# Scaling the transposed dense sums: from VectorE's two multiplies to four ScalarE copies a half

## The chip, the cores and the metric

One core of a Trainium2 chip runs the whole kernel. The metric is the device time of one execution in microseconds (us). Three runs of the kernel before gave 3901.12, 3915.16 and 3921.72 us; their median is 3915.16 us. Durations of single instructions come from one profiled execution.

## What is computed

The reference is a small language-model tower on 4 x 1024 tokens of width 64. It embeds the tokens, runs a convolution-like attention layer over FFTs, then the layer that matters here, then a plain attention layer and an expert layer (8 experts, top 2 by a router). Cut to the part that the change touches:

```
kv_scores, indices = _pk(x, Wq_pk, pk_keys)       # top 16 of 64 x 64 products of keys, by head, with softmax
ind = indices + offsets[None, None, :, None]
k = jnp.einsum('bnhk,bnhkd->bnhd', kv_scores, keys_table[ind])
v = jnp.einsum('bnhk,bnhkd->bnhd', kv_scores, values_table[ind])
sim = jnp.einsum('bihd,bjhd->bhij', q, k)
attn = jax.nn.softmax(jnp.where(causal, sim, neg), axis=-1)
out = jnp.einsum('bhij,bjhd->bhid', attn, v)
return out.reshape(b, n, HEADS * DIM) @ Wo
```

So each token gets, for each of 8 heads, a key row and a value row of 64 numbers: a softmax-weighted sum over 16 picked rows of two tables of 4096 rows a head.

## The kernel before

Three early stages (embedding, convolution, gate) take some 300 us; then `mixer_stage` runs to the end and holds everything else. It works on 16 head pairs (4 batches x 4 pairs, `PAIRS`), each over 1024 tokens as two halves of 512. Of a pair, one head's sums come the **dense** way and the other head's the **gather** way.

Dense: for each of 32 tiles of 128 table rows and each half, TensorE makes scores `D_ps` (line 1374), ScalarE takes exp into `W` (line 1579), VectorE sets to zero what is below the cut (`mask_dense`, line 1743), and TensorE adds table times weights into `acc` (line 1384). After 32 tiles ScalarE copies `acc`, 64 key and 64 value columns on the partitions by 512 tokens, into `kvT` (line 1586). TensorE transposes `kvT` in four blocks of 128 tokens into the shared PSUM bank `X_ps` (line 1494). These are the sums not yet divided by the sum of weights. The inverse of that sum stands in `zr`, one number for each token, so one for each partition after the transposes. Then `post` (lines 1971 to 1977) multiplies by `zr` and writes keys and values of four blocks into `KV`, with one VectorE operation for the keys and one for the values.

Gather: GpSimd fetches 16 rows a token into `G` (line 1356), ScalarE scales each of them into `GT` (`weigh_rows`, line 1647), and VectorE adds them up (`combine`, line 1969) into the other columns of `KV`.

From `KV` TensorE makes the transposed keys (`KK`, line 1498), the attention scores (`S`, lines 1410 and 1417), the transposed scores (`ST`, lines 1430 and 1434; their exp into `PT` is ScalarE's, line 1603) and the weighted values (line 1396).

The order is written out by hand. Time is cut into 22 slots of 64 positions, and each engine runs through all positions `q` in the same sequence, with semaphores between the engines. Tile `c = q - 64` is applied at position `q` and scored and exponentiated three tiles ahead. A pair's work is spread over three slots, so at each position stages of several pairs meet. Small jobs that need the bank `X_ps` stand in a table (`extra_uses`): the transposes of the first half at position 40 of the slot after the pair's own (`post`, n, 0), those of the second half at position 8 of the slot after that (`post`, n, 1). Each such job waits until the job before it has released the bank (`x_taken`). At a position ScalarE does the exp of tile `c + 3`, rows of `GT` (none where the position leaves a remainder of 0 or 1 by 8), the copy of a finished attention output, the exp of `ST`, then its share of the small job (`take_extra`), then steps of the top-k search (`T`). VectorE does the maxima of the scores, its share of the small job of the position before (so `post` at 41 and 9), steps of `T`, `combine` (where the position leaves 0 by 8) and the mask. At positions 1, 3, 9 and 11 of some slots the expert layer's GELU takes the place of the exp of `ST`; it needs another function table on ScalarE, and the next exp needs the old one back.

Of the kernel before, what the change touches and what calls it, by code (L numbers as in the profile page):

```python
# [15 lines left out]
ALU = mybir.AluOpType  # L16
ACT = mybir.ActivationFunctionType
AX = mybir.AxisListType.X

P = 128  # L20
B, N, D = 4, 1024, 64
# [130 lines left out]
def bc(ap, axis, n):  # L152

    shape = list(ap.shape)
    return ap.unsqueeze(axis).broadcast_to(shape[:axis] + [n] + shape[axis:])
# [885 lines left out]
def cycle_of(t):  # L1041

    b, s = divmod(t - 6, 4)
    stages = [(b - 1, 4)] if s == 0 and 0 < b <= B and route_slot(b - 1) == 3 else []
    return stages + ([(b, s)] if 0 <= b < B else [])
# [60 lines left out]
def piece(use):  # L1106

    kind, _, _, r = use
    if kind == "L1T":
        return r // 8, r % 8, 0, r % 8 == 7  # L1110
    if r < 4:
        return 0, r, r * P, r == 3
    return 1, r - 4, max(r - 8, 0) * P, r == 11
# [16 lines left out]
def mixer_stage(nc, a, st, out):  # L1130

    with ExitStack() as ctx:
        m = Mem(nc, ctx, "mx")
        xnT = st["xnT"]
        cnt = Counts()
# [61 lines left out]
        zr = [m.sb(f"zr{i}", [P, NB]) for i in range(2)]  # L1197
# [6 lines left out]
        KV = [m.sb(f"KVs{i}", [P, NB, 4 * D + 2]) for i in range(2)]  # L1204
# [35 lines left out]
        X_ps = m.ps("X", [P, HALF])  # L1240
# [6 lines left out]
        x_ready = m.sem("x_ready")  # L1247
        x_taken = m.sem("x_taken")
# [33 lines left out]
        block = ctx.enter_context(nc.Block())  # L1282
# [290 lines left out]
        def _(act):  # L1573

            def exp_dense(c):
                act.wait_ge(d_ready, c + 1)
                if c >= TILE_RING:
                    act.wait_ge(applied, c - TILE_RING + 1)
                act.activation(W[c % TILE_RING][:, :], D_ps[c % 3][:, :], ACT.Exp).then_inc(p_done, 1)  # L1579

            def take_acc(c):
                n, half, _ = tile_of(c)
                act.wait_ge(applied, c + 1)
                if n or half:
                    act.wait_ge(x_ready, cnt.x[("post", n, 0) if half else ("post", n - 1, 1)] + 1)
                act.activation(kvT[:, :], acc[:, :], ACT.Copy).then_inc(acc_taken, 1)
# [19 lines left out]
            def take_extra(key):  # L1606
                kind, n = key[0], key[1]
                act.wait_ge(x_ready, cnt.x[key] + 1)
                if kind == "qpk":
                    last = act.activation(qpk[:, :], X_ps[:, :], ACT.Copy)  # L1610
                if kind == "sim":
                    if STEPS * n + key[2] // 2:
                        act.wait_ge(near_ready, STEPS * n + key[2] // 2)
                    blocks = slice(key[2] % 2 * 2, key[2] % 2 * 2 + 2)
                    last = act.activation(S[:, blocks, :, :].rearrange("p e j k -> p (e j k)"), X_ps[:, :], ACT.Copy)
                if kind == "U":
                    src = X_ps[:, :].bitcast(BF16)[0:96, :].rearrange("p (g c) -> p g c", g=4)
                    last = act.activation(U[n % 2][:, :, key[2] * 256:(key[2] + 1) * 256], src, ACT.Copy)
                if kind in ("KK", "QQ"):
                    cols = slice(key[2] * HALF, (key[2] + 1) * HALF)  # L1620
                    for x in range(2):
                        last = act.activation((KT if kind == "KK" else QT)[x][lanes[x], cols], X_ps[lanes[x], :], ACT.Copy,
                                              scale=1.0 if kind == "KK" else ATTN_SCALE)
                if kind == "neg":
                    for x in range(2):
                        last = act.activation(QT[x][bias_row[x], key[2] * HALF:(key[2] + 1) * HALF],
                                              X_ps[bias_row[x], :], ACT.Copy, scale=-1.0)
                if kind in ("l1x", "l2x"):
                    last = act.activation(xT[0:D, key[2] * HALF:(key[2] + 1) * HALF], X_ps[0:D, :], ACT.Copy)
                if kind == "proj":  # L1630
                    half = key[2] % 2
                    dst = (KT1, QT1)[key[2] // 2]
                    last = act.activation(dst[0:D + 1, half * HALF:(half + 1) * HALF], X_ps[0:D + 1, :], ACT.Copy,
                                          scale=(1.0, ATTN_SCALE)[key[2] // 2])
                if kind == "l1neg":
                    last = act.activation(QT1[D:D + 1, key[2] * HALF:(key[2] + 1) * HALF], X_ps[D:D + 1, :],
                                          ACT.Copy, scale=-1.0)
                last.then_inc(x_taken, 1)
# [46 lines left out]
            for q in range(SLOTS * SLOT):  # L1685
                t, p = divmod(q, SLOT)
                if q == CONSTS:
                    act.wait_ge(consts_set, 1)
                c = q - SLOT
                if 0 <= c + 3 < PAIRS * SLOT:  # L1690
                    exp_dense(c + 3)
                if 0 <= c < PAIRS * SLOT and c % TILES == TILES - 1:
                    take_acc(c)
                if 0 <= t - 1 < PAIRS:
                    weigh_rows(t - 1, p // 8, p % 8)
                for use in area_uses(q - 2):
                    if use in cnt.weigh and piece(use)[3]:
                        take_o(use)
                for use in area_uses(q):
                    if use in cnt.prob:  # L1700
                        take_area(use)
                key = cnt.x_at.get((t, p))
                if key is not None and key[0] not in ("post", "Y", "l1y", "l2r"):
                    take_extra(key)
                n, r = divmod(q - 4, SLOT)
                if 0 <= n < PAIRS:
                    T(n, r // 32, r % 32)
                for b, s in cycle_of(t):
                    F(b, s, p)

        @block.vector
        def _(dve):
# [245 lines left out]
            def steps_at(r):  # L1958

                return STEPS_AT.get(r % 32, ())  # L1960
# [7 lines left out]
                both = KV[n % 2][:, k, :].rearrange("p (c d) -> p c d", c=2)[:, :, D:2 * D]  # L1968
                dve.tensor_reduce(both, rows, AX, ALU.add).then_inc(kv_ready, 1)  # L1969

            def post(n, half):
                blocks = slice(4 * half, 4 * half + 4)
                dve.wait_ge(x_ready, cnt.x["post", n, half] + 1)
                kv = X_ps[:, :].rearrange("p (j d) -> p j d", j=4)
                scale = bc(zr[n % 2][:, blocks], 2, D)
                dve.tensor_tensor(KV[n % 2][:, blocks, 0:D], kv[:, :, 0:D], scale, ALU.mult)
                dve.tensor_tensor(KV[n % 2][:, blocks, 2 * D:3 * D], kv[:, :, D:2 * D], scale, ALU.mult).then_inc(x_taken, 1)

            def pair_maxima(uses):
                _, n, _, r = uses[0]  # L1980
                indices = [cnt.area[use] for use in uses]
# [97 lines left out]
            for q in range(SLOTS * SLOT):  # L2079
                t, p = divmod(q, SLOT)  # L2080
                if q == CONSTS:
                    constants()
                uses = area_uses(q - 1)
                if uses and uses[0][0] == "S":
                    pair_maxima(uses)
                elif uses and uses[0] in cnt.scored:
                    experts(uses[0]) if uses[0][0] == "MY" else maxima(uses[0])
                key = cnt.x_at.get(divmod(q - 1, SLOT))
                if key is not None:
                    if key[0] == "post":  # L2090
                        post(key[1], key[2])
                    if key[0] in ("Y", "l1y"):
                        invert_sums(key)
                c = q - SLOT
                masked = []

                def mask_of_position():
                    if 0 <= c + 3 < PAIRS * SLOT and not masked:
                        mask_dense(c + 3)
                        masked.append(c + 3)  # L2100

                n, r = divmod(q - 3, SLOT)
                if 0 <= n < PAIRS:
                    for k in steps_at(r):
                        T(n, r // 32, k, mask_of_position)
                if key is not None and key[0] == "Y":
                    add_heads(key, key[1] // HP, key[3])
                if key is not None and key[0] == "l1y":
                    add_heads(key, key[1], key[2])
                n, r = divmod(q - 8 - SLOT, SLOT)  # L2110
                if 0 <= n < PAIRS and r % 8 == 0:
                    combine(n, r // 8)
                for b, s in cycle_of(t):
                    F(b, s, p)
                mask_of_position()
# [91 lines left out]
```

## Time and profile before

| | before |
|---|---|
| median of three runs | 3915.16 us (3901.12 to 3921.72) |
| the profiled execution | 3914.59 us, span 3912.5 us from first to last instruction |
| TensorE matmuls busy | 2973.6 us, 76% |
| VectorE busy | 2788.6 us, 71% |
| ScalarE busy | 2036.4 us, 52% |
| GpSimd busy | 2049.0 us, 52% |
| mean granted TensorE clock | 0.872 |

Busy shares are averages over 3.9 ms in which the leading engine changes. The chain of work that ended last tells more: it is followed back from the last instruction, at each step to what released it or to the instruction before it on its engine. Groups give, for a line and an operation, busy time, mean duration and idle time just before. The timeline gives start, duration and idle time of single instructions.

### The profile page before, as it was taken

Reading aid. Unit: us, or ns where it says so; the run is one execution under the profiler, and the core shown is the slowest. Engines: PE = TensorE matmul, PEld = TensorE weight load, DVE = VectorE, ACT = ScalarE, POOL = GpSimd, SP = SyncE. Lnnn points to the kernel's source line nnn. Section 1 sums busy time; section 2 is a strip of 40 time slices with the busy share of each in tenths; the row PEclk is TensorE's granted clock in tenths of the full one; section 3 lists DMA queues with packets and bytes.
Section 4 is the critical chain, followed back from the end, with each engine's and each line's share of the span. In section 5 each row is a group of like instructions: output and inputs, shape, how many; then the busy total and the mean of one; then the engine's idle time right before and its main releaser. Section 6 shows DMA issues by size and latency. Waiting matters only on the chain.

```text
span 3912.5 us, 39389 instructions
## 1 busy us (share of the span) xinstructions
PE 2973.6 (76%) x9782; PEld 1383.4 (35%) x9782; DVE 2788.6 (71%) x9999; ACT 2036.4 (52%) x4498; POOL 2049.0 (52%) x2095
## 2 busy tenths in 40 slices
PE   4861657868786867878788878787878778788888
PEld 2440223324333333334343434343333434333443
DVE  7678777777776777776778786777768787864423
ACT  3231555555565555556556665555556655555522
POOL 3011666566566666555665565565656565555300
PEclk8985777989797989989888989898989989888999
DMA  1001121212111111111111111111111111111000
GB/s 37 22 8 51 45 67 44 63 41 60 47 58 47 58 47 54 50 51 50 49 58 44 57 44 60 41 58 46 58 45 52 50 54 49 47 55 42 24 3 3
DMA packets 85626, 179.86 MB, mean 46 GB/s; under 512 B 40177, under 2 KB 41107, under 8 KB 85398
## 3 DMA queue, kind: packets, MB, share of 16 engines
q0 software_dynamic: 66560, 135.40, 12.1%
q1 hardware_dynamic: 18838, 41.94, 3.2%
q8 instruction: 79, 1.29, 0.1%
q14 instruction: 149, 1.22, 0.1%
HBM read 176.15 MB, written 1.05 MB: 45 GB/s over the span
## 4 chain that ended last, share of the span: by engine, by line
PE 36%; DVE 31%; another core or an unknown queue 10%; issue 10%; ACT 6%; DVEq 0%; ACTq 0%
PE mx_acc L1384 10%; DVE mx_W L1743 7%; PE mx_O L1396 6%; PE mx_area L1430 5%; PE mx_D L1374 3%; DVE mx_KVs L1969 3%; ACT mx_GT L1647 2%; DVE mx_mx_part L1987 2%; PE mx_area L1410 2%; PE mx_area L1446 1%; ACT mx_W L1579 1%; PE mx_area L1440 1%; DVE mx_mx L1987 1%; PE mx_X L1514 1%
## 5 line engine op out<-in xcount | busy, mean ns | idle before, releaser
L1356 POOL DMA_INDIRECT mx_G<-in_kv_table,mx_slot_i x2048 | 1995.3, 974 | 1386.1 <-issue 611.3
L1384 PE MATMUL mx_acc<-mx_W,mx_table 128*128 128x512 f32 x2048 | 1170.5, 655 | 0.7 <-issue 0.7
L1743 DVE SCALAR_TENSOR_TENSOR mx_W<-mx_D,mx_W 128x512 f32<-128x512 f32 x1024 | 699.5, 683 | 363.4 <-ACT mx_W L1579 239.1
L1579 ACT ACTIVATE mx_W<-mx_D 128x512 f32<-128x512 f32 x1024 | 607.4, 593 | 573.3 <-remote 290.9
L1647 ACT ACTIVATE mx_GT<-mx_G,mx_slot_w 128x128 f32<-128x128 f32 x2048 | 758.9, 494 | 7.4 <-DVE mx_KVs L1969 2.9
L1374 PE MATMUL mx_D<-mx_U,mx_pick_b 96*128 96x512 bf16 x1024 | 431.4, 421 | 139.3 <-remote 63.1
L1384 PEld LDWEIGHTS mx_acc<-mx_W,mx_table 128*128 128x128 f32 x2048 | 433.8, 213 | 211.4 <-issue 134.3
L1603 ACT ACTIVATE mx_PT<-mx_area 128x512 f32<-128x512 f32 x480 | 246.9, 516 | 445.3 <-PE mx_area L1434 153.3
L1396 PE MATMUL mx_O<-mx_PT,mx_KVs 128*65 128x512 f32 (+3 forms) x768 | 335.7, 520 | 129.1 <-ACT mx_OT L1595 63.9
L1410 PE MATMUL mx_area<-mx_KTa,mx_QTa 64*128 64x512 f32 (+3 forms) x384 | 205.3, 620 | 261.6 <-DVE mx_mx_part L1987 102.1
L1969 DVE TENSOR_REDUCE mx_KVs<-mx_GT 128x128 f32<-128x2048 f32 x128 | 292.0, 2281 | 7.0 <-ACT mx_GT L1647 6.9
L1374 PEld LDWEIGHTS mx_D<-mx_U,mx_pick_b 96*128 96x128 bf16 x1024 | 110.1, 108 | 376.1 <-issue 178.8
L1396 PEld LDWEIGHTS mx_O<-mx_PT,mx_KVs 128*65 128x65 f32 x768 | 103.9, 144 | 346.0 <-issue 279.1
L1410 PEld LDWEIGHTS mx_area<-mx_KTa,mx_QTa 64*128 64x128 f32 x384 | 65.0, 211 | 413.7 <-issue 148.6
L1410 PE MATMUL mx_area<-mx_KTb,mx_QTb 64*128 64x512 f32 (+3 forms) x384 | 209.5, 631 | 0.0
L1430 PE MATMUL mx_area<-mx_QTa,mx_KTa 65*128 65x512 f32 (+3 forms) x384 | 160.0, 498 | 8.6 <-DVE mx_mx_part L1987 6.2
L1430 PE MATMUL mx_area<-mx_QTb,mx_KTb 128*128 128x512 f32 (+3 forms) x384 | 164.9, 513 | 0.0
L1987 DVE TENSOR_REDUCE mx_mx_part<-mx_area 128x2 f32<-128x1024 f32 (+3 forms) x128 | 130.5, 1019 | 39.7 <-remote 25.4
L2010 DVE RECIPROCAL mx_rz<-mx_X 128x4 f32<-128x4 f32 x72 | 13.0, 180 | 194.1 <-remote 104.8
L1770 DVE MAX8 mx_V<-mx_S 128x8 f32<-128x64 f32 x512 | 83.7, 217 | 71.9 <-issue 71.4
L1489 PE MATMUL mx_X<-mx_ident_b,mx_PC 128*96 128x128 bf16 x512 | 50.7, 257 | 98.8 <-DVE st_h L2016 63.5
L1660 ACT ACTIVATE mx_hot<-mx_FI 128x864 uint16<-128x864 uint32 x128 | 116.7, 913 | 16.6 <-DVE mx_row L1922 16.6
(382 smaller groups left out, 4446.7 us busy)
## 6 DMA issues: line engine op xcount, KB each, us to landing
mx_table<-in_kv_dense SPq DMA_DIRECT2D x64, 512.0 KB
mx_G<-in_kv_table,mx_slot_i POOLq DMA_INDIRECT x2048
tz_table<-in_c_dft SPq DMA_DIRECT2D x1, 2048.0 KB
tz_table<-in_c_idft SPq DMA_DIRECT2D x8, 256.0 KB, 2.6
out_h<-mx_xc SPq DMA_DIRECT2D x4, 256.0 KB
mx_G<-in_c_pick SPq DMA_DIRECT2D x1, 528.0 KB
st_h<-in_tok_W,em_ids POOLq DMA_INDIRECT x32
st_keys<-in_pk_keys SPq DMA_DIRECT2D x1, 512.0 KB, 4.4
```

The costliest lines, as they stand in the source:

```text
L1356: pool.indirect_dma_start(G[g % RING][:, r, :], None, a["kv_table"], bass.IndirectOffsetOnAxis(slot_i[n % 2][:, k, r:r + 1], 0))\
L1374: pe.matmul(D_ps[c % 3][:, :], pick_b[:, step, :], U[n % 2][:, ih, cols], start=False, stop=True, skip_group_check=True).then_inc(d_ready, 1)
L1384: pe.matmul(acc[:, :], table[:, tile, :], W[c % TILE_RING][:, :], start=(tile == 0), stop=(tile == TILES - 1)).then_inc(applied, 1)
L1396: pe.matmul(O_ps[0:D + 1, first:HALF], values, PT[k % 4][:, first:HALF], start=(kb == 0), stop=last, skip_group_check=True).then_inc(weigh ...
L1410: last = pe.matmul(area[indices[x] % 2][:, 0:w], QT[x][lanes[x], qb * P:qb * P + P], KT[x][lanes[x], kh * HALF:kh * HALF + w], start=True, ...
L1430: last = pe.matmul(bank[:, first:HALF], KT[x][:, kb * P:kb * P + P], QT[x][:, group * HALF + first:(group + 1) * HALF], start=True, stop=n ...
L1579: act.activation(W[c % TILE_RING][:, :], D_ps[c % 3][:, :], ACT.Exp).then_inc(p_done, 1)
L1603: act.activation(PT[k % 4][:, first:HALF], area[index % 2][:, first:HALF], ACT.Gelu if use[0] == "HID" else ACT.Exp).then_inc(prob_ready, 1)
L1647: last = act.activation(GT[:, :, i], G[g % RING][:, i, :], ACT.Copy, scale=slot_w[n % 2][:, k, i:i + 1])
L1743: dve.scalar_tensor_tensor(W[c % TILE_RING][:, :], D_ps[c % 3][:, :], 0.0, W[c % TILE_RING][:, :], ALU.is_ge, ALU.mult).then_inc(w_done, 1)
L1969: dve.tensor_reduce(both, rows, AX, ALU.add).then_inc(kv_ready, 1)
L1987: dve.tensor_reduce(dst, banks[:, :, 0:w], AX, ALU.max).then_inc(scores_taken, 2)
```

## The change

`post` on VectorE is dropped. In its place ScalarE's `take_extra` does four copies at the position of the transposes itself, one for each block of 128 tokens. Each reads 128 columns of `X_ps` as 2 x 64, writes 64 key and 64 value columns of that block of `KV`, and multiplies by the block's column of `zr` as the per-partition scale. The last of the four releases the bank.

```diff
@@ take_extra, ScalarE
+                if kind == "post":
+                    for j in range(4):
+                        block = 4 * key[2] + j
+                        rows = KV[n % 2][:, block, 0:4 * D].rearrange("p (c d) -> p c d", c=2)[:, :, 0:D]
+                        last = act.activation(rows, X_ps[:, j * P:(j + 1) * P].rearrange("p (c d) -> p c d", c=2),
+                                              ACT.Copy, scale=zr[n % 2][:, block:block + 1])
...
-                if key is not None and key[0] not in ("post", "Y", "l1y", "l2r"):
+                if key is not None and key[0] not in ("Y", "l1y", "l2r"):
                     take_extra(key)
...
-            def post(n, half):
-                blocks = slice(4 * half, 4 * half + 4)
-                dve.wait_ge(x_ready, cnt.x["post", n, half] + 1)
-                kv = X_ps[:, :].rearrange("p (j d) -> p j d", j=4)
-                scale = bc(zr[n % 2][:, blocks], 2, D)
-                dve.tensor_tensor(KV[n % 2][:, blocks, 0:D], kv[:, :, 0:D], scale, ALU.mult)
-                dve.tensor_tensor(KV[n % 2][:, blocks, 2 * D:3 * D], kv[:, :, D:2 * D], scale, ALU.mult).then_inc(x_taken, 1)
...
-                    if key[0] == "post":
-                        post(key[1], key[2])
```

Two excerpts show how the instructions stand. Line numbers of the kernel after differ by some lines: 1653 is what 1647 was, 1749 is 1743, 1769 and 1770 are 1763 and 1764, 1975 is 1969, and 1632 is new.

ScalarE before, at positions 8 to 10 of the first slot in which an expert layer follows (the GELU is the pair of line 1603 between the two table loads):

```order
L1618 ACTIVATE mx_U<-mx_X 96x4x256
L1579 ACTIVATE mx_W<-mx_D 128x512
L1647 ACTIVATE mx_GT<-mx_G,mx_slot_w 128x128 x2
L1579 ACTIVATE mx_W<-mx_D 128x512 x2
L1603 ACT_TABLE_LOAD
L1603 ACTIVATE mx_PT<-mx_area 128x512 x2
L1579 ACT_TABLE_LOAD
L1579 ACTIVATE mx_W<-mx_D 128x512
```

ScalarE after, at the same place:

```order
L1618 ACTIVATE mx_U<-mx_X 96x4x256
L1579 ACTIVATE mx_W<-mx_D 128x512
L1653 ACTIVATE mx_GT<-mx_G,mx_slot_w 128x128 x2
L1579 ACTIVATE mx_W<-mx_D 128x512
L1632 ACTIVATE mx_KVs<-mx_X,mx_zr 128x2x64 x4
L1579 ACTIVATE mx_W<-mx_D 128x512
L1603 ACT_TABLE_LOAD
L1603 ACTIVATE mx_PT<-mx_area 128x512 x2
L1579 ACT_TABLE_LOAD
L1579 ACTIVATE mx_W<-mx_D 128x512
```

The four copies stand between two exps of dense tiles, ahead of the table load; the table loads are as many as before.

VectorE before, at positions 8 and 9 (and likewise 40 and 41) of a slot: the mask, the reduction of the gathered rows, the next mask, the two multiplies, then a step of the top-k search:

```order
L1743 SCALAR_TENSOR_TENSOR mx_W<-mx_D,mx_W 128x512
L1969 TENSOR_REDUCE mx_KVs<-mx_GT 128x2x64
L1743 SCALAR_TENSOR_TENSOR mx_W<-mx_D,mx_W 128x512
L1976 TENSOR_TENSOR mx_KVs<-mx_X,mx_zr 128x4x64
L1977 TENSOR_TENSOR mx_KVs<-mx_X,mx_zr 128x4x64
L1763 MAX_INDEX mx_I<-mx_V,mx_S 128x8
L1764 MATCH_REPLACE mx_S<-mx_V,mx_S 128x64 x2
```

VectorE after, at the same place:

```order
L1749 SCALAR_TENSOR_TENSOR mx_W<-mx_D,mx_W 128x512
L1975 TENSOR_REDUCE mx_KVs<-mx_GT 128x2x64
L1749 SCALAR_TENSOR_TENSOR mx_W<-mx_D,mx_W 128x512
L1769 MAX_INDEX mx_I<-mx_V,mx_S 128x8
L1770 MATCH_REPLACE mx_S<-mx_V,mx_S 128x64 x2
```

The search step follows the mask at once. TensorE's order and the queue of loads are the same in both kernels.

## Rows read from the trace of the kernel before

**Rows 1.** The page: busy time, share of the span, instructions of each engine.
```profile
PE 2973.6 (76%) x9782; PEld 1383.4 (35%) x9782; DVE 2788.6 (71%) x9999; ACT 2036.4 (52%) x4498; POOL 2049.0 (52%) x2095
```

**Rows 2.** The page: the chain that ended last, shares by engine.
```profile
PE 36%; DVE 31%; another core or an unknown queue 10%; issue 10%; ACT 6%; DVEq 0%; ACTq 0%
```

**Rows 3.** Groups by line: count | busy us, mean ns | idle before, its enders.
```profile
L1976 DVE TENSOR_TENSOR mx_KVs<-mx_X,mx_zr 128x256 f32<-128x256 f32 x32 | 13.3, 417 | 3.7 <-remote 2.1 <-PE mx_X L1494 1.4
L1977 DVE TENSOR_TENSOR mx_KVs<-mx_X,mx_zr 128x256 f32<-128x256 f32 x32 | 13.3, 415 | 0.0
```

**Rows 4.** The chain piece by piece (start, us, what): first and last such places.
```profile
512.95 0.43 DVE mx_KVs L1976
513.38 0.33 DVE mx_KVs L1977
...
2988.53 0.33 DVE mx_KVs L1976
2988.86 0.33 DVE mx_KVs L1977
```

**Rows 5.** The chain from 1517.3 to 1521 us, around a pair's first half.
```profile
1518.29 0.44 PE mx_X L1494 x4
```

**Rows 6.** Line 1977: count, ns min/median/max, first and last start; then its waiters.
```profile
L1977 DVE TENSOR_TENSOR mx_KVs<-mx_X,mx_zr x32: 412/415/422, 513.3 to 3714.2; 128x256 f32<-128x256 f32 x32
...
who waited for it (us, times):
```

**Rows 7.** Groups of ScalarE by line and form.
```profile
L1647 ACT ACTIVATE mx_GT<-mx_G,mx_slot_w 128x128 f32<-128x128 f32 x2048 | 758.9, 494 | 7.4 <-DVE mx_KVs L1969 2.9 <-issue 2.4 <-DMA mx_G<-in_kv_table,mx_slot_i 1.6
...
L1603 ACT ACTIVATE mx_PT<-mx_area 128x128 f32<-128x128 f32 x64 | 18.7, 293 | 52.0 <-PE mx_area L1434 25.3 <-remote 22.2 <-issue 4.4
```

**Rows 8.** Timeline: start, us, instruction [idle before]; three copies, then the place at 1518 us.
```profile
1421.13 1.08 ACT L1647 ACTIVATE mx_GT<-mx_G,mx_slot_w 128x128 f32<-128x128 f32 x3
...
1518.13 0.60 PE L1494 MATMUL mx_X<-mx_ident,mx_kvT 128*128 128x128 f32 x4
...
1518.99 0.60 ACT L1579 ACTIVATE mx_W<-mx_D 128x512 f32<-128x512 f32 x1
...
1521.87 0.69 DVE L1743 SCALAR_TENSOR_TENSOR mx_W<-mx_D,mx_W 128x512 f32<-128x512 f32 x1
...
1525.01 1.02 PE L1384 MATMUL mx_acc<-mx_W,mx_table 128*128 128x512 f32 x2
```

**Rows 9.** Timeline at the three places before an expert layer's GELU.
```profile
2250.64 0.60 PE L1494 MATMUL mx_X<-mx_ident,mx_kvT 128*128 128x128 f32 x4
...
2251.49 0.60 ACT L1579 ACTIVATE mx_W<-mx_D 128x512 f32<-128x512 f32 x1 [0.92 <-PE mx_D L1374]
...
3094.77 0.60 PE L1494 MATMUL mx_X<-mx_ident,mx_kvT 128*128 128x128 f32 x4
...
3095.62 0.60 ACT L1579 ACTIVATE mx_W<-mx_D 128x512 f32<-128x512 f32 x1 [0.92 <-PE mx_D L1374]
...
3712.23 0.60 ACT L1603 ACTIVATE mx_PT<-mx_area 128x512 f32<-128x512 f32 x1 [7.94 <-PE mx_area L1451]
```

**Rows 10.** The chain at the first two of these places.
```profile
2252.11 1.13 ACT L1603
...
3096.23 2.30 DVE mx_KVs L1969
...
3098.81 1.28 ACT L1579
```

**Rows 11.** The chain at a place that VectorE leads.
```profile
1417.75 0.30 ACT mx_GT L1647
...
1418.08 2.29 DVE mx_KVs L1969
```

**Rows 12.** Who waited for whom: us in total, times, longest.
```profile
DVE mx_W L1743 <- ACT mx_W L1579: 239.1, 153, 8.8
...
PE mx_D L1374 <- DVE mx_W L1743: 62.1, 24, 33.1
```

## The prediction

> **What bounds the kernel now.** I read the page's busy times first, then its chain of work that ended last, then the groups of the lines that the change touches, and then the stretches around them. No engine is full: TensorE's matmuls are busy for 76% of the span, VectorE 71%, ScalarE 52% [rows 1]. In the chain TensorE has 36% and VectorE 31%, ScalarE only 6% [rows 2]. So the lead changes hands between TensorE and VectorE, and only work on the leader of the moment shortens anything. ScalarE, which is to take the work over, is mostly waiting.
>
> **The part that is removed.** VectorE has 32 operations of line 1976 (13.3 us) and 32 of line 1977 (13.3 us), 26.6 us in all, which is 0.83 us in each of 32 places, two per head pair [rows 3]. If all of it were on the path, 26.6 us would be the most that could come off. But the chain holds these two lines in nine places only: 0.43 and 0.33 us in the first, about as much in the second (609 us), and 0.33 and 0.33 us in each of seven more (812, 1017, 1217, 1421, 2149, 2471 and 2988 us) [rows 4], where the first and the last place stand. That sums to 0.76 + 0.75 + 7 x 0.66 = **6.1 us**. In the other 23 places another engine ends the wait. At 1518 to 1521 us, for instance, the chain runs from matmul to matmul through the transposes of line 1494, and the two multiplies of VectorE just after lie beside it [rows 5]. Nobody waited for line 1977, although it is what releases the shared bank X: the list of its waiters is empty [rows 6]. So an earlier or later release of that bank is costed at nothing; the cover is that the next user of X stands two or more positions further on, and a position lasts (3714.2 - 513.3) / (15.5 x 64) = 3.2 us, since 15.5 slots of 64 positions lie between its first and its last instruction [rows 6]. If that cover were gone, each release would cost up to the 1.4 us that is worked out next.
>
> **The part that is added.** ScalarE gets four copies of 128 columns in each place, 128 in all, each with a scale read from memory. Before holds no such copy from PSUM. The nearest row is line 1647: the same function and size, also with a scale from memory, but from SBUF; one takes 494 ns, and three in a row 1.08 us, so each further one adds (1.08 - 0.494) / 2 = 0.293 us [rows 7, 8]. Four make 0.494 + 3 x 0.293 = **1.38 us**. The price from above is four full durations, 4 x 0.494 = 1.98 us. From below it is the exp of 128 columns from PSUM without such a scale, 293 ns [rows 7], which with the same overlap of 0.2 us gives 0.293 + 3 x 0.093 = 0.57 us. I take 1.38 us, since line 1647 differs in the source alone. In sum ScalarE gets 32 x 1.38 = 44 us more and stands at 53% of the span. The built program has as many table loads as before.
>
> The rows show three such copies overlapping. The Trainium skill (VectorE: DVE Perf Modes, "The TRN2 errata") speaks against small pieces: SBUF-source operations pay a fixed latency per instruction, so many small tiles pay it each time, and 512 elements or more are advised. Paid in full it would be the 1.98 us, and the sum below would be 1.2 us higher; the overlap in the rows makes me stay with 1.38.
>
> **Where the added part can hurt.** ScalarE works in a fixed order. The copies stand at the end of their position (40 or 8 of a slot) and wait for the transposes that TensorE does last in it; behind them is the next dense exp. In front they meet little, since at positions with remainder 0 no row of GT is scaled. Take the place at 1518 us [rows 8]. The transposes end at 1518.13 + 0.60 = 1518.73, so the copies would run to 1520.11, and the exp that now starts at 1518.99 would start 1.1 us late. Counting tiles (it is the 365th exp), VectorE masks that tile at 1521.87, which becomes 1521.04 without the two multiplies, and TensorE applies it at 1525.01. The exp would be over at 1520.7, so nobody is late: three tiles of lead cover the copies. The next position has no GT rows either, and its scores' exp would be late by under a microsecond, while TensorE wants the result two positions on.
>
> The cover is missing where ScalarE itself is on the chain. That is so where expert layers follow: at position 9 ScalarE loads a table, does two GELU and loads the table back, a load of 1.28 us, and the chain runs through it [rows 10]. There are three such places. In the first the transposes end at 2251.24, the copies would hold ScalarE to 2252.62, and the exp that now starts at 2251.49 moves by 1.13 us [rows 9]. In the second they end at 3095.37, and 3095.62 becomes 3096.75: 1.13 us again. In the third ScalarE idles 7.94 us, and the copies go into that gap [rows 9]. So **+2.3 us**; with the price from above it is 2 x 1.73 = 3.5 us, and 5.2 us if the third place paid too.
>
> **The sum.** -6.13 + 2.26 = -3.9 us. The profiled execution took 3914.59 us around its span of 3912.5, and lies 0.6 below the median of 3915.16. So the time is 3914.59 - 3.9 = 3910.7, or **3911 us**, no change that a measurement of this kernel can tell, since 0.5% (19.6 us) is about its resolution.
>
> **Rivals.** (a) The gain is taken up. What VectorE gives back in nine places is lost to the next late thing. In its favour: where VectorE leads at 1421 us, ScalarE's scaling of rows stands in the chain just ahead of VectorE's reduction, so two engines are nearly level there [rows 11]. Against it: TensorE waits for VectorE's masks, 62.1 us in 24 waits [rows 12]. Then only the 2.3 us stay: 3917 us.
>
> (b) ScalarE becomes the gate, and the kernel is slower. The place is the dense exp behind the copies; VectorE's mask of that tile would find it unfinished. VectorE already waits for this exp 153 times, 239.1 us in sum [rows 12]. The price is 1.38 us in each of 32 places, 44 us: 3959 us. It decides from the point at which VectorE reaches the mask less than 1.1 us after the exp's present end and TensorE then has no tile in hand. In the place of [rows 8] VectorE comes 2.3 us after that end and TensorE 5.4, which speaks against it.
>
> (c) VectorE's work counts wherever it stands. It runs some positions behind TensorE, and time saved off the chain could shorten a later wait, such as the maxima that TensorE waits for. All 26.6 us would come off: 3888 us, faster by 0.7%. Against it: TensorE is on the chain beside most of the 23 places, and the saving is gone when VectorE waits next.
>
> (d) The copies hide in the expert places also, because VectorE's reduction of 2.3 us stands beside the table load in the second of them [rows 10]: 3914.59 - 6.13 = 3908 us.
>
> **How the numbers follow.** Chances: the forecast 0.54, (a) 0.28, (b) 0.07, (c) 0.07, (d) 0.04. For the range I take the lowest of the near cases, 3908.5, less the 14.0 us by which the lowest of the three runs lies under their median (3915.16 - 3901.12): 3894. Above, no gain and three expert places at 1.98 us, 3914.59 + 5.9 = 3920.5, plus the 6.6 us by which the highest run lies over the median (3921.72 - 3915.16): 3927. This leaves out (b), (c) and some 0.05 of spread, 0.19 in all. Faster by over 0.5% is (c): 0.07. Slower by over 0.5% is (b): 0.07. Within: 0.86.
>
> **What the profile after would show.** VectorE's busy time falls by about 27 us and ScalarE's rises by about 44 (less if copies from PSUM are cheaper: the group of the new line gives the mean and the busy time). The new line has few or no waiters, and TensorE's rows are the same in number. Around 1421 us the chain passes from the mask straight to the match operations, with no multiply between; at the two expert places the table load starts some 1.1 us later after the transposes than now. The prediction is wrong if VectorE's waits for the dense exp grow by tens of microseconds (b), if TensorE's waits for VectorE shrink by over 15 us (c), or if TensorE then waits for bank X behind the copies.

## The result

The changed kernel takes **3933.55 us** in the median of 15 runs (3903.82 to 3950.11); the kernel before, on the same chips, 3912.44 us (3900.09 to 3930.63, 15 runs). The ratio is 1.0052, with a 95% interval of 1.0031 to 1.0072. It is slower by some 20 us where 4 us less were forecast, and the time lies outside the predicted range.

The profile after is of an execution of 3944.99 us. Its page: busy times, then the chain by engine, against [rows 1, 2].

```profile
PE 2995.0 (76%) x9782; PEld 1392.0 (35%) x9782; DVE 2768.9 (70%) x9935; ACT 2063.5 (52%) x4626; POOL 2045.1 (52%) x2095
...
PE 37%; DVE 28%; another core or an unknown queue 11%; issue 9%; ACT 7%; ACTq 0%; DVEq 0%
```

The change did what it says. VectorE has 64 operations and 19.7 us less, ScalarE 128 copies and 27.1 us more. In these two profiles TensorE, whose instructions are the same, is busy for 21.4 us more, and its mean granted clock is 0.866 where it was 0.872.

The new line, by its source (count, ns min/median/max, then what ScalarE waited for, and who waited for it), and its group (busy us, mean ns):

```profile
L1632 ACT ACTIVATE mx_KVs<-mx_X,mx_zr x128: 356/368/389, 518.3 to 3743.5; 128x128 f32<-128x128 f32 x128
its engine sat idle before it (us, times) until:
  PE mx_X L1494: 15.4, 11
  remote: 9.0, 2
  issue: 2.8, 3
who waited for it (us, times):
```

```profile
L1632 ACT ACTIVATE mx_KVs<-mx_X,mx_zr 128x128 f32<-128x128 f32 x128 | 36.3, 370 | 27.3 <-PE mx_X L1494 15.4 <-remote 9.0 <-issue 2.8
```

Nobody waited for the copies. They hold ScalarE for 36.3 us, and it waits for the transposes another 27.3 us in sum. In the first expert place the timeline (start, us, instruction) shows a place of 1.14 us behind a wait of 0.70 us:

```profile
2275.99 0.60 PE L1494 MATMUL mx_X<-mx_ident,mx_kvT 128*128 128x128 f32 x4
...
2276.62 1.14 ACT L1632 ACTIVATE mx_KVs<-mx_X,mx_zr 128x128 f32<-128x128 f32 x4 [0.70 <-PE mx_X L1494]
2277.64 0.61 ACT L1579 ACTIVATE mx_W<-mx_D 128x512 f32<-128x512 f32 x1
2278.27 1.28 ACT L1603 ACT_TABLE_LOAD   x1
```

Waits grew where the added work has its reader: VectorE's for the dense exp went from 239.1 us [rows 12] to 275.3, while TensorE's for the masks fell from 62.1 to 48.6 (in the list of waits: us in total, times, longest):

```profile
DVE mx_W L1749 <- ACT mx_W L1579: 275.3, 171, 7.4
...
PE mx_D L1374 <- DVE mx_W L1749: 48.6, 15, 33.1
```

That looks like rival (b), ScalarE as the gate. The experiments were made to see whether it is.

### The profile page after: what moved, and what is told of

Read it like the earlier page. It is cut to its first block, busy times and chain, and to the rows that moved or that the text cites. A ratio compares the mean times of both kernels' runs of the same rounds, so it can differ in the third digit from the quotient of the medians.

```text
span 3942.9 us, 39453 instructions
## 1 busy us (share of the span) xinstructions
PE 2995.0 (76%) x9782; PEld 1392.0 (35%) x9782; DVE 2768.9 (70%) x9935; ACT 2063.5 (52%) x4626; POOL 2045.1 (52%) x2095
## 4 chain that ended last, share of the span: by engine, by line
PE 37%; DVE 28%; another core or an unknown queue 11%; issue 9%; ACT 7%; ACTq 0%; DVEq 0%
PE mx_acc L1384 12%; PE mx_O L1396 6%; DVE mx_W L1749 6%; PE mx_area L1430 5%; PE mx_D L1374 4%; ACT mx_GT L1653 3%; DVE mx_KVs L1975 2%; DVE mx_mx_part L1985 2%; ACT mx_W L1579 2%; PE mx_area L1410 2%; DVE mx_mx L1985 1%; PE mx_area L1446 1%; PE mx_area L1440 1%; PE mx_X L1514 1%
## 5 line engine op out<-in xcount | busy, mean ns | idle before, releaser
L1384 PE MATMUL mx_acc<-mx_W,mx_table 128*128 128x512 f32 x2048 | 1182.8, 661 | 0.4 <-issue 0.2
L1749 DVE SCALAR_TENSOR_TENSOR mx_W<-mx_D,mx_W 128x512 f32<-128x512 f32 x1024 | 699.9, 684 | 407.4 <-ACT mx_W L1579 275.3
```

Of the source, the lines that this page charges most:

```text
L1384: pe.matmul(acc[:, :], table[:, tile, :], W[c % TILE_RING][:, :], start=(tile == 0), stop=(tile == TILES - 1)).then_inc(applied, 1)
L1749: dve.scalar_tensor_tensor(W[c % TILE_RING][:, :], D_ps[c % 3][:, :], 0.0, W[c % TILE_RING][:, :], ALU.is_ge, ALU.mult).then_inc(w_done, 1)
```

## The experiments

Every ratio below is against the kernel before on the same chip, 10 to 12 runs (one with 6) against 22 to 35; chips differ by up to 1%, so only ratios are compared. A run's granted clock *c* also tells how long it was at the lower of TensorE's two levels (1.2 GHz, recorded as 0.5; 2.4 GHz is 1.0): 2 x (1 - *c*) x span. "Idle" work or copies are ones whose result nobody reads. "Low" and "full" are the change of the time at either level, means over these runs, with a standard error of 4 to 11 us.

| run | what VectorE and ScalarE do | ratio [95%] | low, us | full, us |
|---|---|---|---|---|
| e1 | second half only on ScalarE | 1.0007 [0.9987, 1.0027] | +18 | -16 |
| e2 | first half only on ScalarE | **1.0040** [1.0023, 1.0057] | +23 | -8 |
| e3 | both, copies one position later | **1.0051** [1.0031, 1.0072] | +44 | -21 |
| e4 | before + idle ScalarE copies at 8 | 0.9999 [0.9979, 1.0019] | +9 | -8 |
| e5 | before + idle ScalarE copies at 40 | 1.0005 [0.9987, 1.0023] | -6 | +7 |
| e6 | first half scaled by nobody | **1.0067** [1.0045, 1.0088] | +33 | -10 |
| e7 | first half on ScalarE, idle work on VectorE | 1.0008 [0.9989, 1.0027] | -14 | +15 |
| e8 | before + idle ScalarE copies at 16 | 1.0004 [0.9979, 1.0028] | -11 | +13 |
| e9 | e6 + idle work on VectorE | 1.0005 [0.9979, 1.0031] | +1 | +4 |
| e10 | second half scaled by nobody | 1.0014 [0.9988, 1.0040] | +7 | 0 |
| e11 | VectorE's work at 41 twice | 0.9987 [0.9957, 1.0016] | 0 | -4 |
| e12 | changed + idle work at 9 and 41 | 0.9978 [0.9952, 1.0005] | -18 | +11 |
| e13 | changed + idle work at 41 | 1.0007 [0.9981, 1.0033] | +15 | -14 |
| e14 | changed + VectorE waits for the copies at 41 | **1.0040** [1.0017, 1.0063] | +19 | -5 |
| e15 | before, mask first at 41 | 1.0003 [0.9980, 1.0025] | -1 | +1 |
| e16 | changed, mask first at 41 | 1.0022 [0.9997, 1.0048] | +18 | -12 |
| e17 | changed + VectorE held at 41 | **1.0064** [1.0033, 1.0096] | +31 | -9 |
| e18 | changed + idle work at 57 | **1.0046** [1.0021, 1.0070] | +28 | -12 |

### Which half, and is it ScalarE's time or its wait?

The first theory (T1) was that ScalarE has no room behind position 8, where GT rows and the copies of `KK` and `QQ` come close together. Its rivals: the wait for the transposes at the head of ScalarE's queue (T2), and another layout of the instructions alone (T3). e1 and e2 take one half each. Here is e2's edit against the kernel before, beside the copies that the change adds to `take_extra`; e1 has 0 and 1 exchanged:

```diff
-                if key is not None and key[0] not in ("post", "Y", "l1y", "l2r"):
+                if key is not None and key[0] not in ("Y", "l1y", "l2r") and (key[0] != "post" or key[2] == 0):
...
-                    if key[0] == "post":
+                    if key[0] == "post" and key[2] == 1:
```

> Only the second half (position 8) is copied by ScalarE; the first half (position 40) stays on VectorE. T1 (ScalarE's dense stretch, positions 10 to 15, has no room for what the copies add at position 8): all of the loss of the full change and half of its gain, ratio 1.004 to 1.008, and a loss at positions 12 to 15 of about 30 us over the 16 slots. T3 (any 128 more instructions redraw the core's pauses): half of the loss, about 1.002.

> Only the first half (position 40) is copied by ScalarE; the second (position 8) stays on VectorE. T1: no loss, since positions 41 to 48 have few GT rows and no KK or QQ copies: ratio 0.997 to 1.001. T3 (instructions alone): half of the loss, about 1.002. If the first half carries the loss instead, 1.004 or more, T1 falls.

Measured: the second half costs nothing that can be told (1.0007), the first has the loss (1.0040). T1's place was wrong.

e3 does the copies one position later, behind the next exp, where the transposes have long run (at its own position `post` is left out again):

```diff
+                earlier = cnt.x_at.get(divmod(q - 1, SLOT))
+                if earlier is not None and earlier[0] == "post":
+                    take_extra(earlier)
```

> Both halves by ScalarE, but the four copies stand one position later, right behind the exp of position 9 (or 41): the transposes have long run by then, and ScalarE doesn't wait the 0.70 us for them. T1 (the time of the copies, 1.14 us each place, is what positions 10 to 15 lack): most of the loss stays, ratio 1.003 or more. T2 (the wait at the head of ScalarE's queue is the cost): the loss is gone and the gain on VectorE is left, ratio 0.997 to 1.000.

The group of the copies in e3 (busy us, mean ns, idle before) has 6.7 us of waiting left of 27.3:

```profile
L1632 ACT ACTIVATE mx_KVs<-mx_X,mx_zr 128x128 f32<-128x128 f32 x128 | 36.4, 375 | 6.7 <-PE mx_X L1494 6.7
```

The loss is 1.0051, as in the full change. T2 falls: the wait is nearly gone and the loss is there.

e4, e5 and e8 leave VectorE alone and add copies that nobody reads to ScalarE, at positions 8, 40 and 16:

```diff
+                if p == 8 and 0 <= t - 2 < PAIRS:
+                    for j in range(4):
+                        act.activation(sham[:, 112 * j:112 * j + 112], ident[:, 0:112], ACT.Copy, scale=expert_id[:, j:j + 1])
```

> The kernel before, with nothing moved, and four copies of 112 columns that nobody needs added on ScalarE at position 8 in 16 slots, with a pointer as scale, from SBUF and with no wait: some 1.2 to 1.4 us each place, 20 us in sum. T1: the loss shows without any gain, ratio 1.004 to 1.010, at positions 12 to 15. T2: no loss (nothing is waited for), 0.999 to 1.001. T3 can't be told from T1 by this alone; the same copies at position 16 are to tell it.

> The kernel before with four copies of 112 columns that nobody needs added on ScalarE at position 40 in 16 slots (as in the run at position 8, which cost nothing); VectorE unchanged. T4 (the first half's loss of 14 us comes from the 1.1 to 1.4 us that ScalarE is held at position 40): ratio 1.003 or more. T5 (it comes from what leaves VectorE there): 0.999 to 1.001. T3 (it comes from another layout of the instructions): anything within 1.004, with no tie to the place.

> The kernel before with the four copies of 112 columns that nobody needs on ScalarE at position 16 instead, in the stretch where the topk work is. T4 (only position 40 has no room): 0.999 to 1.001. T3 (any additional instructions move the layout): a loss or gain of up to 0.4% without a reason in the place; with the runs at positions 8 and 40 it gives the spread that layout alone makes.

0.9999, 1.0005 and 1.0004. 64 such copies cost nothing in any of the three places, so ScalarE's time isn't the cause, at position 40 either (T4), and another layout of ScalarE's instructions does not do it. Rival (b) falls with them, though its sign, the longer wait for exp, had appeared. By the source of line 1708 in e4, one such copy from SBUF takes 378 ns:

```profile
L1708 ACT ACTIVATE mx_sham<-mx_ident,mx_expert_id x64: 373/378/389, 605.9 to 3666.8; 128x112 bf16<-128x112 f32 x64
```

### It is the work that left VectorE

What is left is the part that was counted as a gain (T5). e6 takes VectorE's work at position 41 away and gives it to nobody; e7 gives it to ScalarE and leaves idle work on VectorE:

```diff
@@ e6, post
+                if half == 0:
+                    dve.tensor_tensor(KV[n % 2][:, 0, 0:1], kv[:, 0, 0:1], zr[n % 2][:, 0:1], ALU.mult).then_inc(x_taken, 1)
+                    return
@@ e7, post (and the copies of e2)
+                if half == 0:
+                    for x in range(2):
+                        dve.tensor_tensor(sham[:, x], KV[n % 2][:, blocks, (2 * x + 1) * D:(2 * x + 1) * D + 56],
+                                          bc(zr[n % 2][:, blocks], 2, 56), ALU.mult)
+                    return
```

> The first half is scaled by nobody: at position 41 VectorE only multiplies one column (to free the bank), and ScalarE does nothing there; the dense columns of KV hold 0.25. It leaves out the scaling of half of the dense sums, two operations of 0.83 us in sum in 16 slots, 13 us of VectorE. T4: a gain, 3 to 13 us, ratio 0.997 to 0.999. T5 (VectorE running ahead there is itself what costs): a loss, 1.002 or more, as with the first half on ScalarE.

> The first half by ScalarE, and VectorE still does two multiplications of 224 columns at position 41 that nobody needs, behind the same wait for the transposes. T4: the loss stays, with no gain to set against it: ratio 1.004 or more. T5: the loss goes, 0.999 to 1.001.

e6, with nothing added on ScalarE and 0.6 us less on VectorE in 16 places, has the highest ratio of all: **1.0067**. e7, with ScalarE's copies and idle work on VectorE, is at 1.0008. The idle operations, by their source in e7, last about as long as those that they stand for [rows 3]:

```profile
L1985 DVE TENSOR_TENSOR mx_sham<-mx_KVs,mx_zr x32: 377/384/393, 516.5 to 3635.6; 128x224 bf16<-128x224 f32 x32
```

e6 also changes what KV holds. e9 is its control: the same contents, with idle work read from the bank.

> As the run with the first half unscaled (KV's dense columns hold 0.25, ScalarE does nothing there; it leaves out the scaling of the first half of the dense sums), but VectorE does two multiplications of 224 columns from the bank at position 41, written to a tile that nobody reads. T5 (the work that VectorE no longer has at position 41 is the cost): the loss of 0.67% goes, ratio 0.999 to 1.001. T6 (the loss there came from the other contents of KV or the longer set-up): it stays, 1.004 or more.

1.0005: it was the work, not the contents (T6).

```diff
@@ e9, post, in the place of e6's line
+                    for x in range(2):
+                        last = dve.tensor_tensor(sham[:, x], kv[:, :, x * D:x * D + 56], bc(zr[n % 2][:, blocks], 2, 56), ALU.mult)
+                    last.then_inc(x_taken, 1)
@@ e12, VectorE's positions
+                    if key[0] == "post":
+                        sham_post(key[1], key[2])
```

e10 is e6 for the second half. e11 is the kernel before with e9's loop ahead of the two operations of the first half. In e12 `sham_post` is e7's loop behind the wait for `x_ready`; e13 does it for the first half alone, e18 at position 57 without the wait. e10 asks whether any work that leaves VectorE costs, e11 what more of it does at 41, e12 whether idle work repairs the full change, e13 whether position 41 alone does so.

> The second half is scaled by nobody (one column on VectorE at position 9 to free the bank; KV's dense columns hold 0.25; the scaling of the second half of the dense sums is left out). If any work that leaves VectorE costs: 1.003 or more. If only position 41 does (T5 with its place): 0.997 to 1.001. If the contents of KV cost (T6): 1.004 or more, like the first half.

> The kernel before with VectorE's two operations at position 41 twice: another two of 224 columns, 0.77 us in 16 slots, 12.3 us in sum, ScalarE unchanged. If VectorE's work there is worth its time on the path: ratio 1.001 to 1.003. T5 in its strong form (work at position 41 keeps TensorE's clock up or spreads its waits): 0.996 to 1.000.

> The changed kernel, both halves on ScalarE, with two multiplications of 224 columns that nobody needs left on VectorE behind the old wait at positions 9 and 41. T5: the loss of 0.52% goes although more is done: 0.999 to 1.002. T4 (ScalarE's time is the cost, and VectorE's gain was set against it): 1.006 or more.

> The changed kernel with the two multiplications that nobody needs left on VectorE at position 41 only, none at position 9. T5 (the place is position 41): the loss goes, 0.997 to 1.001. If the work at position 9 did its part in the run with both: half of the loss or more stays, 1.002 or more.

e10 is at 1.0014, unclear, but its interval ends below that of e6 (1.0040 against 1.0045); e11 at 0.9987: twice the work costs nothing; e12 at 0.9978 and e13 at 1.0007: with the idle work back the loss is gone, though both engines do more than in the changed kernel. The loss belongs to VectorE's missing 0.7 to 0.8 us at position 41.

e18 puts the same idle work at position 57. TensorE's record has it busy for 0.85 of the time from there to position 60, in e18's profile, and for 0.69 from 41 to 48, so it does not quite run without a stop:

> The changed kernel with the two multiplications that nobody needs on VectorE at position 57, where TensorE runs without a stop, instead of position 41. T5 with its place (what comes behind position 41 is what is hurt): the loss stays, 1.003 to 1.008. T9 (idle work on VectorE helps wherever it stands): it goes, 0.997 to 1.002.

The loss stays, 1.0046. So a busier VectorE alone does not help; the place matters. The intervals of e18 and e13, which differ in the place, still overlap a little (e18's begins at 1.0021, e13's ends at 1.0033); those of e18 and e12 do not.

### Time or activity?

Does the missing work matter because VectorE's top-k steps behind it run sooner (T7), or because the engine is not busy then (T8)? e14 and e17 hold VectorE without work; e15 and e16 put the mask ahead of the step.

```diff
@@ e14 (e17 waits for `applied, q - SLOT + 1` instead)
+                    if key[0] == "post" and key[2] == 0:
+                        dve.wait_ge(x_taken, cnt.x[key] + 1)
@@ e15, e16
+                if p == 41:
+                    mask_of_position()
```

> The changed kernel, but at position 41 VectorE does no work that nobody needs: it waits until ScalarE's four copies are done, and goes on to the topk step then. T7 (what counts is when VectorE's topk steps run, so any hold of about 1 us there does): the loss goes, 0.997 to 1.001, and position 46 keeps to some 10 us. T8 (what counts is that VectorE is busy there): the loss stays, 1.003 or more, and position 46 takes 12 us or more.

> The kernel before with nothing added: at position 41 VectorE makes the mask of the dense tile ahead of the topk step, not behind it, so that the topk steps of the first positions after 41 start about 0.7 us later. T7: like the run with the work twice, 0.996 to 1.001, position 46 at 10 us or less. T8: no change or a loss from the later step, 1.000 to 1.003.

> The changed kernel with the mask ahead of the topk step at position 41. T7: the loss goes and the gain on VectorE is left, 0.995 to 1.000, the version that could beat both. T8: the loss stays, 1.003 or more.

> The changed kernel, with VectorE held at position 41, without work, until TensorE has applied the dense tile of that position: in the trace of before that ends 1.02 us after the tile starts, where VectorE began its next step (1.04 us) behind its two operations. In the run that waited for ScalarE's copies the hold ended before VectorE got there, so that it tested nothing. T7 (the time at which the topk steps run is what counts): the loss goes, 0.997 to 1.002. T8 (VectorE has to be busy there): it stays, 1.003 or more.

e14 and e17 keep the loss, e15 changes nothing, e16 lies between (1.0022). But e14's hold was mostly over when VectorE came, and e17's held in a part of the slots only. Its timeline in two slots, VectorE alone (TensorE applies the tile of position 41 from 1715.90 on in the first, from 1922.73 on in the second):

```profile
1716.18 2.29 DVE L1975 TENSOR_REDUCE mx_KVs<-mx_GT 128x128 f32<-128x2048 f32 x1
...
1718.38 0.68 DVE L1749 SCALAR_TENSOR_TENSOR mx_W<-mx_D,mx_W 128x512 f32<-128x512 f32 x1
1718.98 0.08 DVE L1769 MATCH_VALUE_LOAD mx_I<-mx_V,mx_S 128x8 f32 x1
```

```profile
1922.49 0.68 DVE L1749 SCALAR_TENSOR_TENSOR mx_W<-mx_D,mx_W 128x512 f32<-128x512 f32 x1
1923.79 0.09 DVE L1769 MATCH_VALUE_LOAD mx_I<-mx_V,mx_S 128x8 f32 x1 [0.62 <-issue]
```

In the second VectorE was held for 0.62 us. In the first it came late from the reduction of 2.29 us, and the step follows the mask at once. Idle work delays both kinds. In e12, in the slot of the first piece, it stands between mask and step:

```profile
1710.42 2.29 DVE L1976 TENSOR_REDUCE mx_KVs<-mx_GT 128x128 f32<-128x2048 f32 x1
...
1712.62 0.68 DVE L1750 SCALAR_TENSOR_TENSOR mx_W<-mx_D,mx_W 128x512 f32<-128x512 f32 x1
1713.22 0.68 DVE L1982 TENSOR_TENSOR mx_sham<-mx_KVs,mx_zr 128x224 bf16<-128x224 f32 x2
1713.82 0.09 DVE L1770 MATCH_VALUE_LOAD mx_I<-mx_V,mx_S 128x8 f32 x1
```

So e14 and e17 don't refute T7: they never delayed the late slots. e16 did, without idle work: in four of the 13 slots that the next section uses, VectorE's step starts over 3.65 us behind TensorE's apply, which it does in none in the changed kernel. With that a part of the loss seems to go (1.0022, with an interval that holds both 1 and 1.0040), which speaks for T7. T7 against T8 stays open.

### Where the time is lost

From the timelines of all 20 profiles, I compare the time from TensorE's apply of the tile of position 41 to that of position 48. Of the 16 slots 13 are used; left out are the first and the 13th, whose time there is much shorter, and the last, which has no search steps. In the seven kernels with the loss (changed, e2, e3, e6, e14, e17, e18) the mean is 26.61 us, in the thirteen others 25.47: 1.14 us more (standard error 0.3), 15 us in 13 slots. The 13th slot goes the other way (20.1 against 23.2 us); over all 15 slots with search steps the difference is 12 us (standard error 4). Chips don't explain it: where the kernel before takes some 3912 us, the sums over 13 slots are 342 against 328 us, where it takes some 3877, 349 against 335 (341 without e11). So most of the loss, some 20 us in the mean of these seven kernels, lies in this stretch, right behind the missing work. Single profiles do not separate so well: e1 and e4, without a loss, have 346 and 352 us there, the changed kernel 337.

The start of the top-k step at 41, counted from that apply to the step's first replace operation, goes with it. Where it starts 3.2 to 3.65 us later, the stretch takes 27.0 us (66 slots); at 3.65 to 4.5 it takes 25.9 (59 slots), at 2.2 to 2.8 24.6 (36). Of the slots of the seven losing kernels none starts at 3.65 to 4.5, of the others 59 of 169, as if VectorE's work had moved the late slots out of the worst moment. That is in favour of T7, but only as a pattern: at like starts the losing kernels are slower too (27.7 against 26.3 us at 3.2 to 3.65).

What such a stretch looks like: e2's timeline in one slot, from position 44 on (start, us, instruction, idle time before it and its releaser).

```profile
1726.34 1.04 PE L1508 MATMUL mx_X<-mx_ident,mx_mx 128*65 128x128 f32 x8
1726.85 0.35 DVE L1776 MAX8 mx_V<-mx_S 128x8 f32<-128x64 f32 x2 [0.31 <-issue]
...
1728.27 0.36 DVE L1776 MAX8 mx_V<-mx_S 128x8 f32<-128x64 f32 x2 [1.06 <-issue]
...
1734.59 0.23 DVE L1781 FIND_INDEX8 mx_I<-mx_V,mx_S 128x8 uint32<-128x64 f32 x1 [1.31 <-issue]
...
1738.20 0.59 ACT L1626 ACTIVATE mx_QTa<-mx_X 1x512 f32<-1x512 f32 x1 [6.48 <-remote]
...
1741.42 1.94 PE L1396 MATMUL mx_O<-mx_PT,mx_KVs 128*65 128x512 f32 x2 [10.96 <-ACT mx_OT L1595]
```

TensorE's products of line 1508 end at 1727.38 by their record (the ends of matmuls in a profile are modelled), but ScalarE, idle for the last 6.48 us, begins to copy them at 1738.20, 10.8 us later, and TensorE then waits 10.96 us for ScalarE. Meanwhile VectorE's short operations stand up to 1.3 us apart with no wait that the profile names. e2's windows over this stretch (length; busy us and count of PE, PEld, DVE, ACT and POOL; PEclk, DMA share, GB/s):

```profile
1724.00:1728.00 4.00, 4.00 (x21) 2.48 (x19) 2.90 (x16) 1.90 (x6) 3.09 (x4) 1.00 0.18 52
1728.00:1732.00 4.00, 2.46 (x10) 0.95 (x8) 1.69 (x8) 0.60 (x1) 2.94 (x4) 1.00 0.17 49
1732.00:1736.00 4.00, 0.00 (x0) 0.00 (x0) 0.55 (x3) 0.00 (x0) 2.83 (x3) 0.80 0.17 49
1736.00:1740.00 4.00, 0.00 (x0) 0.00 (x0) 0.10 (x1) 1.79 (x4) 0.00 (x0) 0.50 0.05 16
1740.00:1744.00 4.00, 2.58 (x4) 1.11 (x5) 3.13 (x20) 2.81 (x8) 1.90 (x2) 0.50 0.11 33
1744.00:1748.00 4.00, 4.00 (x16) 2.37 (x15) 2.59 (x3) 2.48 (x6) 1.36 (x2) 0.92 0.30 109
```

TensorE is full, then has nothing on record for 8 us; the clock falls from 1.00 to 0.50 in that pause and is at 0.50 when the matmuls come back. Since its last signals come late, the record does not show how much of the pause TensorE stood still. Of the DMA queues only that of the gathered rows moves anything from 1724 to 1741 us (packets, MB, share), so neither a load of tables nor one of instructions stands in the pause:

```profile
q0 software_dynamic: 339, 0.67, 13.4%
```

In e11 VectorE comes later in the same slot, and there the pause is short:

```profile
1719.48 1.04 PE L1509 MATMUL mx_X<-mx_ident,mx_mx 128*65 128x128 f32 x8
...
1724.72 0.59 ACT L1627 ACTIVATE mx_QTa<-mx_X 1x512 f32<-1x512 f32 x1
...
1727.93 1.27 PE L1397 MATMUL mx_O<-mx_PT,mx_KVs 128*65 128x512 f32 x2 [3.23 <-issue]
```

4.2 us from the products' end (1720.52) to the copy instead of 10.8. From the apply of position 46 to that of 47 this slot takes 6.7 us in e11, 10.4 in e1 and 15.1 in e2.

The columns "low" and "full" of the table go with the loss but don't explain it alone. All six of e2, e3, e6, e14, e17 and e18 have 5 to 21 us less at the full clock and 19 to 44 us more at the lower one. In the profiled executions of the changed kernel and the one before it is the same: 2 x (1 - 0.866) x 3942.9 = 1057 us at the lower level against 2 x (1 - 0.872) x 3912.5 = 1002, so +55 us, and -25 us at the full one. But e1, e13 and e16, where no loss can be told, also have 15 to 18 us more at the lower level, and 12 to 16 less at the full one. Nor is it always more work at half speed. In e6's profile, at the highest ratio, TensorE is busy for less than before, so its added time is waiting:

```profile
PE 2969.1 (76%) x9782; PEld 1385.0 (35%) x9782; DVE 2780.5 (71%) x9985; ACT 2035.4 (52%) x4498; POOL 2054.6 (52%) x2095
```

What the lower clock adds to the longer pause is not shown.

## Why the prediction was wrong, point by point

- **The removed part.** 64 operations went, as counted, but they held VectorE for 23.9 us and not 26.6: the second of a pair starts 0.33 us after the first, which lasts 0.42 [rows 3, 4], so 0.83 us in each place counts the overlap twice. VectorE's busy time fell by 19.7 us; 4.2 us came back in its other operations. At the place at 1421 us the chain now passes from the mask straight to the match operations, as predicted (the chain piece by piece: start, us, what):

```profile
1431.88 2.29 DVE mx_KVs L1975
1434.17 0.59 DVE mx_W L1749
1434.77 0.19 DVE mx_I L1769
```

- **The step that failed** stands ahead of all terms: "only work on the leader of the moment shortens anything", so 23 of 32 places were worth zero and none could be negative. The bound from below was missing for work that is taken away. e6 measures it: the first half's work, with nothing in its place, is worth **+0.67%** (0.45 to 0.88), 26 us on 3912, the other way. No rival had this; (a) to (d) all asked how much of the gain is left or what ScalarE adds. The prediction asked who waits for the two operations, not what VectorE does right behind them, in a stretch in which TensorE pauses. How the earlier start of that work becomes the loss stays open (T7, T8).
- **The added part.** The price was too high: four copies take 1.14 us, not 1.38, and 36.3 us in sum, not 44, because a copy takes 370 ns where line 1647 takes 494 [rows 7]. "Line 1647 differs in the source alone" was wrong: it also writes numbers that lie 16 apart (`GT[:, :, i]`), and e4's copies from SBUF without that, with a bf16 output, take 378 ns for 112 columns. The Trainium skill (VectorE: DVE Perf Modes, "The TRN2 errata") gives ScalarE a fixed 224 cycles from SBUF and 172 from PSUM; at its 1.2 GHz that is an estimate of 43 ns in favour of PSUM. The trace agrees in the sign (370 ns for 128 columns from PSUM, 378 for 112 from SBUF).
- **The cover.** "Three tiles of lead cover the copies" held: nobody waited for line 1632, and e4, e5 and e8 show that such copies cost nothing in three places. What the prediction named as a sign of (b), VectorE's waits for exp growing by tens of us (+36.2), appeared without (b) being the cause. In e12, which has the same copies and no loss, these waits are 250.6 us in its list of waits, against 239.1 before and 275.3 in the changed kernel.
- **The expert places.** The first table load starts 1.68 us after the transposes (2278.27 - 2276.59) where it was 2252.11 - 2251.24 = 0.87 [rows 9, 10]: 0.81 us later, not 1.13, since the price was too high. The second place moved by the same 0.81 us. Right in kind, and small beside the loss.
- **The range** ended at 3927 us: its upper end held no gain, ScalarE's price and the spread of the runs, and nothing for a loss by work that is taken away.

No version beat the kernel before by more than the runs can tell. The changed kernel with idle work at both places (e12) comes nearest, 0.9978 with an interval that holds 1.

## What to carry to other kernels

Work that leaves an engine moves everything behind it on that engine to an earlier time; ask what this work then meets, as one does for added work, and leave the bound below a gain open to a loss. To tell a cost from a shift, put idle work back in the same place (e7, e12, e13) and in another (e18): these runs told apart what the waits in the trace had suggested wrongly.

## What was not expected of the hardware

- Less work alone can be slower by 0.67% (e6), and idle work on VectorE can take that away (e9: 1.0005).
- TensorE's signals can come 4 to 11 us after the recorded end of its products (4.2 in e11, 10.8 in e2); in e2's stretch VectorE's operations of 0.1 to 0.4 us stand up to 1.3 us apart with no named wait. What holds both up was not settled: no run took away the top-k operations or the products there. Nor was it settled whether the missing work counts by its time or by the engine's activity (T7, T8).
- A ScalarE copy of 128 columns with a scale from memory takes 370 ns from PSUM with runs of 64 numbers in the output, and 494 ns from SBUF where the output's numbers lie 16 apart.
